# Lookup table prepared by GpSimd, maxima turned by quarter-column products, and a new order of steps and banks

### Which function is being tuned?

```python
x = x + tanh(g_xattn[0]) * L0_xattn(layernorm(x), ctx, mask, mask, Wq, bq, Wk, bk, Wv, bv)  # 16 heads of 8, softmax over 256 keys
x = x + tanh(g_ffn[0]) * L0_ffn(layernorm(x), w_r, b_r, w1, b1, w2, b2)    # router keeps half of the rows; gelu; 256 -> 1024 -> 256
x = x + tanh(g_xattn[1]) * L1_xattn(layernorm(x), ctx, ctx, gamma)          # 8 heads of 16, no projections
x = x + tanh(g_ffn[1]) * L1_ffn(layernorm(x), lut, gate_idx, up_idx, down_idx)

def L1_ffn(x, lut, gate_idx, up_idx, down_idx):      # lut has 16 entries
    h = silu(x @ lut[gate_idx].T) * (x @ lut[up_idx].T)   # 688 x 256 indices each
    return h @ lut[down_idx].T
```

### What does the change do?

The step `table` moves from VectorE's list to GpSimd's, between `idx.1.0` and `idx.2.0`; its operation that scales and adds in one becomes two (eleven operations in all). A turn makes, for each half, four products of 32 columns of the maxima with the identity, in place of one transpose. `evq0.0.0` and the ramp masks of chunks 3, 7 and 8 move from ScalarE to VectorE. On GpSimd `swap` moves behind the first `pow`, and `widen.0.1`, which waits for `v1`, ahead of `idx.8.0` and `join0.0.0`. The step `y` waits for the keys as well. The order of steps and the banks of all the engines but SyncE are new, with 16 warm-up products in place of 11.

```diff
     "pe": """
-        warm.68.0@0 warm.77.0@1 mrow.0.0@2 projk.0.0@6 projq.0.0@7 val0.0.0@6 projq.1.0@3 warm.62.0@4 selk0.0.0@2 selq0.0.0@5 projk.1.0@1 selq0.0.1@0
-        selk0.0.1@7 warm.33.0@4 max0.0.0@2 max0.0.1@0 selq0.1.0@5 warm.38.0@4 selk0.1.0@7 selq0.1.1@2 selk0.1.1@5 turn0.0.0@0 val0.1.0@4 max0.0.2@2
-        max0.0.3@6 lut.0.0@1 lut.0.1 lut.0.2 exp0.0.0@4 exp0.0.1@6 max0.0.4@2 lut.0.3 turn0.0.1@5 lut.1.0@0 max0.0.5@2 exp0.0.2@4 max0.0.6@6 lut.1.1
...
+        warm.33.0@5 warm.16.0@6 warm.8.0@2 warm.78.0@5 warm.20.0@6 warm.66.0@6 warm.40.0@2 warm.72.0@4 warm.58.0@7 warm.46.0@7 mrow.0.0@3 warm.32.0@2
+        projk.0.0@1 projq.0.0@2 projk.1.0@0 selk0.0.0@6 selq0.0.0@0 projq.1.0@4 val0.0.0@3 max0.0.0@0 max0.0.1@6 selk0.1.0@2 selk0.1.1@3 selq0.1.0@1
+        selq0.0.1@4 selk0.0.1@5 selq0.1.1@7 turn0.0.0@1 lut.0.0@6 max0.0.2@4 exp0.0.0@0 max0.0.3@2 lut.0.1 lut.0.2 lut.0.3 lut.1.0@5 val0.1.0@4
+        max0.0.4@2 max0.0.5@0 exp0.0.1@6 lut.1.1 lut.1.2 turn0.0.1@2 lut.1.3 lut.2.0@4 max0.0.6@2 exp0.0.2@6 lut.2.1 turn0.0.2@0 lut.2.2 lut.2.3
...
     "act": """
-        zeros.0.0 ctx.0.0 first.0.0 ctx.1.0 zeros.0.1 mtake.0.0 zeros.0.2 khigh.0.0 qhigh.0.0 qhigh.1.0 evk0.0.0 evq0.0.0 evq0.0.1 khigh.1.0 evk0.0.1
-        value0.0.0 evq0.1.0 evk0.1.0 evq0.1.1 evk0.1.1 value0.1.0 mask.0.3 exp0.0.0 exp0.0.1 mask.1.3 place.0.0 exp0.0.2 mask.2.3 place.1.0 exp0.0.3
-        place.2.0 mask.3.3 exp0.0.4 gates.0.0 exp0.0.5 exp0.0.6 place.3.0 exp0.0.7 keys.0.0 mask.4.3 take0.0.0 take0.0.1 place.4.0 mask.5.3 exp0.1.0
...
+        zeros.0.2 ctx.0.0 first.0.0 ctx.1.0 zeros.0.0 zeros.0.1 mtake.0.0 khigh.0.0 qhigh.0.0 khigh.1.0 evk0.0.0 gates.0.0 qhigh.1.0 value0.0.0
+        evk0.1.0 evk0.1.1 evq0.1.0 evq0.0.1 evk0.0.1 mask.0.3 exp0.0.0 evq0.1.1 place.0.0 mask.1.3 value0.1.0 exp0.0.1 mask.2.3 exp0.0.2 place.1.0
+        place.2.0 exp0.0.3 exp0.0.4 exp0.0.5 place.3.0 exp0.0.6 exp0.0.7 mask.4.3 take0.0.0 take0.0.1 exp0.1.0 place.4.0 exp0.1.1 mask.5.3 exp0.1.2
...
     "dve": """
-        blank.0.0 cols.0.0 stats.0.0 stats.1.0 scale.0.0 place.0.0 scale.1.0 ktake.0.0 maskrows.0.0 krest.0.0 qrest.0.0 table.0.0 qrest.1.0 ktake.1.0
-        mask.0.0 krest.1.0 max0.0.0 max0.0.1 mask.0.1 mask.0.2 add0.0.0 max0.0.2 max0.0.3 mask.1.0 mask.1.1 max0.0.4 add0.0.1 mask.1.2 mask.2.0
...
+        blank.0.0 cols.0.0 stats.0.0 place.0.0 scale.0.0 stats.1.0 ktake.0.0 maskrows.0.0 krest.0.0 qrest.0.0 ktake.1.0 scale.1.0 evq0.0.0 krest.1.0
+        qrest.1.0 max0.0.0 max0.0.1 mask.0.0 mask.0.1 mask.0.2 add0.0.0 mask.1.0 max0.0.2 mask.1.1 max0.0.3 mask.1.2 mask.2.0 max0.0.4 max0.0.5
+        add0.0.1 mask.2.1 mask.2.2 max0.0.6 add0.0.2 mask.3.0 mask.3.1 max0.0.7 mask.3.2 mask.3.3 add0.0.3 mask.4.0 max0.1.0 max0.1.1 max0.1.2
+        add0.1.2 add0.1.3 mask.7.0 divide0.0.0 mask.7.1 maskany.0.0 mask.7.2 divide0.0.1 mask.7.3 stats.0.1 mask.8.0 mask.8.1 scale.0.1 mask.8.2
+        mask.8.3 divide0.1.0 divide0.1.1 stats.1.1 router.0.0 scale.1.1 router.1.0 router.0.1 y.0.0 stats.0.2 scale.0.2 router.1.1 max1.0.0 max1.0.1
...
     "pool": """
-        ident.0.0 clear.0.0 swap.0.0 idx.0.0 pow.0.0 pow.1.0 idx.1.0 ones.0.0 widen.0.0 idx.2.0 idx.3.0 idx.4.0 idx.5.0 idx.6.0 idx.7.0 join0.0.0
-        idx.8.0 pow.0.1 join0.1.0 pow.1.1 bias.0.0 pow.0.2 widen.0.1 bias.1.0 pow.1.2 join1.0.0 pow.0.3 pow.1.3""",
+        ident.0.0 clear.0.0 ones.0.0 idx.0.0 pow.0.0 swap.0.0 pow.1.0 idx.1.0 table.0.0 idx.2.0 idx.3.0 idx.4.0 idx.5.0 widen.0.0 idx.6.0 idx.7.0
+        widen.0.1 idx.8.0 join0.0.0 pow.0.1 join0.1.0 pow.1.1 bias.0.0 pow.0.2 bias.1.0 pow.1.2 join1.0.0 pow.0.3 pow.1.3""",
...
                     pe.wait_ge(ident_set, 2)
                     pe.wait_ge(maxima_ready[i][b], 2 * k + 2)
                     for s in range(HALVES):
-                        last = nc.tensor.transpose(o[:, 128 * s:128 * s + 128], mxw[i][:, (NB * b + k) if i else k, s, :], ident[:, :])
+                        for j in range(4):
+                            last = mm(o[32 * j:32 * j + 32, 128 * s:128 * s + 128],
+                                      mxw[i][:, (NB * b + k) if i else k, s, 32 * j:32 * j + 32], ident[:, :])
                     last.then_inc(shift_turned[i][b], 1)
...
-                elif name == "table":
-
-                    dve.wait_ge(tables_loaded, 16)
-                    nc.vector.tensor_scalar(ramp[:, :], entry[:, RAMP:RAMP + 1], -1.0, 1.0, ALU.mult, ALU.add).then_inc(ramp_ready, 1)
...
                     dve.wait_ge(mlp0_ready, b + 1)
                     dve.wait_ge(bias_kept, b + 1)
+                    dve.wait_ge(keys_ready, 3)
                     nc.vector.scalar_tensor_tensor(out=x2[:, b, :], in0=bank("down0", b, 0)[:, 0:T], scalar=tgs[:, b:b + 1], in1=yb[:, b, :],
                                                    op0=ALU.mult, op1=ALU.add).then_inc(mlp0_added, 1)
...
+                elif name == "table":
+
+                    pool.wait_ge(tables_loaded, 16)
+                    nc.gpsimd.tensor_scalar(ramp[:, :], entry[:, RAMP:RAMP + 1], -1.0, 1.0, ALU.mult, ALU.add).then_inc(ramp_ready, 1)
+                    nc.gpsimd.tensor_copy(coef[:, :], lut).then_inc(coef_ready, 1)
+                    pool.wait_ge(near_loaded, 32)
+                    pool.wait_ge(coef_ready, 2)
+                    last = coef[:, RAMP:RAMP + 1]
+                    nc.gpsimd.tensor_scalar(last, near[:, 0, RAMP:RAMP + 1], -2.0, None, ALU.mult).then_inc(coef_ready, 1)
+                    pool.wait_ge(coef_ready, 3)
+                    nc.gpsimd.tensor_tensor(last, last, lut[:, RAMP:RAMP + 1], ALU.add).then_inc(coef_ready, 1)
+                    pool.wait_ge(coef_ready, 4)
+                    nc.gpsimd.tensor_tensor(last, last, near[:, 1, RAMP:RAMP + 1], ALU.add).then_inc(coef_ready, 1)
+                    pool.wait_ge(coef_ready, 5)
+                    nc.gpsimd.tensor_copy(pieces[:, :, 0], coef[:, :]).then_inc(pieces_ready, 1)
+                    pool.wait_ge(pieces_ready, 1)
+                    nc.gpsimd.tensor_tensor(rest[:, 0, :], coef[:, :], pieces[:, :, 0], ALU.subtract).then_inc(pieces_ready, 1)
+                    pool.wait_ge(pieces_ready, 2)
+                    nc.gpsimd.tensor_copy(pieces[:, :, 1], rest[:, 0, :]).then_inc(pieces_ready, 1)
+                    pool.wait_ge(pieces_ready, 3)
+                    nc.gpsimd.tensor_tensor(rest[:, 1, :], rest[:, 0, :], pieces[:, :, 1], ALU.subtract).then_inc(pieces_ready, 1)
+                    pool.wait_ge(pieces_ready, 4)
+                    nc.gpsimd.tensor_copy(pieces[:, :, 2], rest[:, 1, :]).then_inc(pieces_ready, 1)
+                    pool.wait_ge(pieces_ready, 5)
+                    nc.gpsimd.tensor_tensor(table[:, :, :], eye32.unsqueeze(1).to_broadcast([128, LG * PIECES, 32]),
+                                            pieces[:, :, :].rearrange("p k c -> p (k c)").unsqueeze(2).to_broadcast([128, LG * PIECES, 32]),
+                                            ALU.mult).then_inc(table_ready, 1)
```

More of the change, by code:

```diff
@@ L127 @@
     "pe": """
-        warm.68.0@0 warm.77.0@1 mrow.0.0@2 projk.0.0@6 projq.0.0@7 val0.0.0@6 projq.1.0@3 warm.62.0@4 selk0.0.0@2 selq0.0.0@5 projk.1.0@1 selq0.0.1@0
-        selk0.0.1@7 warm.33.0@4 max0.0.0@2 max0.0.1@0 selq0.1.0@5 warm.38.0@4 selk0.1.0@7 selq0.1.1@2 selk0.1.1@5 turn0.0.0@0 val0.1.0@4 max0.0.2@2
-        max0.0.3@6 lut.0.0@1 lut.0.1 lut.0.2 exp0.0.0@4 exp0.0.1@6 max0.0.4@2 lut.0.3 turn0.0.1@5 lut.1.0@0 max0.0.5@2 exp0.0.2@4 max0.0.6@6 lut.1.1
-        lut.1.2 lut.1.3 lut.2.0@1 lut.2.1 max0.0.7@4 max0.1.0@6 exp0.0.3@2 lut.2.2 lut.2.3 turn0.0.2@0 turn0.0.3@5 pv0.0.0@4 exp0.0.4@0 max0.1.1@6
@@ L132 @@
[L132 to L139, removed]
@@ L140 @@
-        turn1.1.1@2 den1.0.0@6 exp1.1.2@2 exp1.1.3@4 pv1.1.0@0 pv1.1.1 warm.60.0@5 turnx3.0.0@4 up1.0.0@2 up1.0.1@4 up1.0.2@7 up1.0.3@3 up1.0.4@2
-        down1.0.0@6 turnx3.1.0@1 down1.0.1 up1.0.5@3 up1.1.0@1 up1.1.1@0 down1.0.2 down1.0.3 up1.1.2@1 down1.1.0@2 down1.0.4 down1.1.1 down1.1.2
-        up1.1.3@5 up1.1.4@4 up1.1.5@0 down1.1.3 down1.0.5 down1.1.4 down1.1.5""",
-    "act": """
-        zeros.0.0 ctx.0.0 first.0.0 ctx.1.0 zeros.0.1 mtake.0.0 zeros.0.2 khigh.0.0 qhigh.0.0 qhigh.1.0 evk0.0.0 evq0.0.0 evq0.0.1 khigh.1.0 evk0.0.1
-        value0.0.0 evq0.1.0 evk0.1.0 evq0.1.1 evk0.1.1 value0.1.0 mask.0.3 exp0.0.0 exp0.0.1 mask.1.3 place.0.0 exp0.0.2 mask.2.3 place.1.0 exp0.0.3
-        place.2.0 mask.3.3 exp0.0.4 gates.0.0 exp0.0.5 exp0.0.6 place.3.0 exp0.0.7 keys.0.0 mask.4.3 take0.0.0 take0.0.1 place.4.0 mask.5.3 exp0.1.0
[L147 to L150, removed]
@@ L151 @@
-    "dve": """
-        blank.0.0 cols.0.0 stats.0.0 stats.1.0 scale.0.0 place.0.0 scale.1.0 ktake.0.0 maskrows.0.0 krest.0.0 qrest.0.0 table.0.0 qrest.1.0 ktake.1.0
-        mask.0.0 krest.1.0 max0.0.0 max0.0.1 mask.0.1 mask.0.2 add0.0.0 max0.0.2 max0.0.3 mask.1.0 mask.1.1 max0.0.4 add0.0.1 mask.1.2 mask.2.0
[L154 to L160, removed]
@@ new lines @@
```

(30 more changed lines are left out.)

### Where does the old version spend its time?

How to read it: one execution, slowest core, us unless ns; L and a number is a source line. 1 busy time by engine, 2 the same in 40 slices (tenths; PEclk the granted TensorE clock), 3 DMA queues, 4 the chain that set the end, 5 groups by cost and what they waited for, 6 DMA issues and landing times.

```text
span 117.8 us, 3150 instructions; the slowest of 8 cores (114.8 to 117.8 us)
## 1 busy us (share of the span) xinstructions
PE 108.5 (92%) x1231; PEld 75.6 (64%) x1231; DVE 89.0 (76%) x180; ACT 76.7 (65%) x123; POOL 19.3 (16%) x47
## 2 busy tenths in 40 slices
PE   2499999999969969999999999999999998999990
PEld 0158996556535525645549689888685655999960
DVE  5988699999999838999979958198697577822141
ACT  7662899898938967999999870345561965342120
POOL 7898000000000031000050140700100210100000
PEclk9999999999999999999999999999999999999999
DMA  3999999999999815200000000000000000000002
GB/s 61 190 108 129 143 154 173 166 164 171 178 319 279 315 44 90 49 0 6 6 0 0 6 3 0 0 0 0 6 0 0 0 6 0 0 6 0 0 0 89
DMA packets 4255, 8.42 MB, mean 71 GB/s; under 512 B 657, under 2 KB 2577, under 8 KB 4242
## 3 DMA queue, kind: packets, MB, share of 16 engines
q0 software_dynamic: 1296, 4.26, 24.4%
q1 hardware_dynamic: 2514, 3.50, 9.4%
q10 hardware_dynamic: 432, 0.46, 2.2%
HBM read 12.22 MB, written 0.26 MB: 106 GB/s over the span
## 4 chain that ended last, share of the span: by engine, by line
PE 90%; DVE 2%; DMA 2%; issue 2%; SPq 1%; ACT 0%
PE psum L457 85%; PE psum L551 3%; DMA mrow_row<-in_mrow 2%; DVE mxw L922 1%; SPq L432 1%; PE psum L612 1%; DVE ctx L994 0%; DVE att L1004 0%; PE psum L641 0%; DVE stat L804 0%; PE psum L607 0%; ACT xT L773 0%; DVE mv L806 0%; DVE rstd L808 0%
## 5 line engine op out<-in xcount | busy, mean ns | idle before, releaser
L922 DVE TENSOR_REDUCE mxw<-psum 128x4 f32<-128x1024 f32 x24 | 28.6, 1219 | 3.5 <-PE psum L457 3.5
L752 ACT ACTIVATE P<-psum 128x1024 f32<-128x1024 f32 x24 | 23.8, 1030 | 6.4 <-PE psum L457 6.2
L457 PE MATMUL psum<-masks,table 128*32 128x512 bf16 (+2 forms) x432 | 24.7, 359 | 1.1 <-issue 1.1
L913 DVE TENSOR_SCALAR masks<-idx,tables 128x2048 bf16<-128x2048 bf16 (+2 forms) x27 | 18.2, 697 | 2.5 <-PE psum L457 2.4
L457 PEld LDWEIGHTS psum<-masks,table 128*32 128x32 bf16 x432 | 10.8, 96 | 10.8 <-issue 2.3
L735 ACT ACTIVATE masks<-idx,ramp 128x2048 bf16<-128x2048 bf16 (+2 forms) x9 | 16.6, 1847 | 0.5 <-PE psum L457 0.5
L457 PE MATMUL psum<-P,V 128*32 128x256 f32 x192 | 12.4, 383 | 0.0
L1022 POOL TENSOR_TENSOR rstd<-rstd,mhalf 128x1 f32<-128x1 f32 x8 | 4.8, 598 | 39.5 <-DVE rstd L808 39.5
L777 ACT ACTIVATE idx<-psum,later 128x128 f32<-128x128 f32 x16 | 4.7, 368 | 7.1 <-PE psum L457 7.1
L1066 POOL TENSOR_TENSOR att<-att,kf 128x256 f32<-128x256 f32 x3 | 2.2, 727 | 42.1 <-ACT kf L766 42.1
L787 ACT ACTIVATE th<-psum 128x128 f32<-128x128 f32 (+1 forms) x12 | 3.3, 276 | 7.8 <-PE psum L457 7.1
(11 more groups left out here) (146 smaller groups left out, 187.6 us busy)
## 6 DMA issues: line engine op xcount, KB each, us to landing
idx<-in_indices POOLq DMA_DIRECT2D x6, 512.0 KB, 14.2
w<-in_L_ffn_w SPq DMA_DIRECT2D x2, 1024.0 KB, 12.4
idx<-in_indices POOLq DMA_DIRECT2D x2, 352.0 KB, 14.0
V<-in_v SPq DMA_DIRECT2D x1, 512.0 KB, 15.0
idx<-in_indices POOLq DMA_DIRECT2D x1, 384.0 KB, 5.2
later<-in_later SPq DMA_DIRECT2D x1, 324.5 KB, 8.1
xin<-in_x SPq DMA_DIRECT2D x2, 128.0 KB, 3.2
ctx<-in_ctx ACTq DMA_DIRECT2D x2, 128.0 KB, 4.2
```

Of the source, the lines that this page charges most:

```text
L457: return nc.tensor.matmul(o, l, r, start=start, stop=stop, skip_group_check=True)
L752: nc.scalar.activation(to, score_banks(name, b, k).rearrange("p j n -> p (j n)"), ACT.Exp, scale=L.scale).then_inc(probs_ready[i][b], 1)
L913: nc.vector.tensor_scalar(to, index, entry[:, k:k + 1], None, ALU.is_equal).then_inc(index_masks_ready["dve"], 1)
L922: nc.vector.tensor_reduce(to, score_banks(name, b, k).rearrange("p j (s t) -> p j s t", s=HALVES), AX.X, ALU.max, negate=True).then_inc(ma ...
```

### What were the times without the change?

| | before |
|---|---|
| median of three runs | 121.66 us (121.29 to 122.97) |
| profiled execution: time, span of the slowest core (core 5) | 119.63 us, 117.8 us |
| spans of the 8 cores | 114.8 to 117.8 us |
| busy: PE, DVE, ACT, POOL | 108.5 (92%), 89.0 (76%), 76.7 (65%), 19.3 (16%) us |
| chain that ended last | PE 90%, DVE 2%, DMA 2%, issue 2% |
| ramp mask on ACT, mask on DVE (128x2048 bf16), mean of one | 1847 ns, 697 ns |
| value products, 128x32 weights on 128x256 fp32 | 192, 12.4 us busy |
| PE busy from 30 to 50 us, from 50 to 70 us | 18.05 us, 20.00 us |

### Faster or slower?

New time over old: 1.0364, so slower.

| | before | after |
|---|---|---|
| median | 121.55 us (121.19 to 122.97, 5 runs) | 124.49 us (123.29 to 126.84, 5 runs) |
| ratio | 1 | 1.0364, 95% interval 1.0286 to 1.0442 |
| profiled execution: time, slowest span | 119.63 us, 117.8 us | 126.84 us, 125.1 us (core 1) |
| median of the 8 spans | 115.7 us | 120.8 us |
| spans of cores 0 and 4 (clock 1.000 in both) | 114.8, 115.2 us | 119.5, 118.8 us |

The kernel became slower.

The account below looks back on a forecast made before the run. TensorE was taken to bound the kernel, with 90% of the span in the chain of waits. The sum was 121.66 - 1.0 (table) + 0.5 (masks) - 0.5 (order) = 120.66 us, say 120.7 us, range 118.6 to 122.7 us.

Parts of the forecast that it names:

- the step that was called near neutral: TensorE's turns: two transposes of 273 ns against two groups of four products at 65 ns, 0.5 us per turn, about the same.
- The removal from VectorE: Start of the kernel: of 2.4 us of table work taken off VectorE, 1 us gained, one query eviction moved to VectorE included.
- Three ramp masks from ScalarE to VectorE: VectorE's full stretch: three masks at about 0.7 us each add 2.1 us there, giving back up to 0.5 us.
- Table on GpSimd: GpSimd: ten small operations at about 0.5 us and one large, about 6.5 us with waits, ending near 16 us; has slack.
- late index copies: Six index copies start near 16 us, not 8.02 us; transfers run dry some 4 us, expected covered by the masks' slack.
- The other side of the forecast: VectorE and TensorE wait for chunks 2 to 5, about 3 us reach the end: 124.5 us; slower by over 2%: 0.14.
- The order: TensorE between 30 and 50 us: the new order may close some of 2 us of idle time, 0.5 us gained.

### Why was the prediction wrong?

The forecast was 120.7 us; the kernel took 124.49 us against 121.55 us, a ratio of 1.0364 (1.0286 to 1.0442). The main cause is the step that was called near neutral: a turn by quarter-column products in place of two transposes. The products alone in the kernel before made it slower by 2.65% (1.34 to 3.97%), and with the transposes put back into the changed kernel the loss fell to 1.33% (0.21 to 2.45%). Two terms that were counted as gains, 1 us for taking the table from VectorE and 0.5 us for the new order, did not come either.

**The turn, the step that failed.** The prediction set a transpose of 273 ns, twice per turn, against eight quarter products at 65 ns each: 0.5 us on either side. The 273 ns is how long one instruction is under way, and the 65 ns is what one record of the value products adds to TensorE's busy time; the two were compared as if they were the same thing. The 65 ns is moreover half a product, as each of the 96 value products has two records among the 192. Taken alike, as busy time, 24 transposes were 4.5 us, 0.375 us per turn, and the 96 quarter products, which the trace keeps as 192 records too, 7.5 us, 0.625 us per turn: 3.0 us over twelve turns, on an engine that carries 90% of the chain of waits. Three turns in a row say the same, 0.72 us with transposes against 1.45 us with the products. Whole-width ordinary products in the kernel before were also busy for 7.5 us, in 48 records, with a ratio of 1.0157 (1.0004 to 1.031), so the split is not what raised the busy time. An ordinary fp32 product stands in the trace twice, a transpose once. In the changed kernel, on a core with the full clock in both profiles, TensorE worked 2.0 us more and idled 1.6 us more behind the first 12 us, which makes the 3.6 us by which that core's span grew (115.2 to 118.8 us).

The Trainium skill, page "TensorE: Matmul & The Clock Gate", section "Part 4: PE-mode transpose", describes a transpose as a matmul with a mode of its own against the identity, seen at about 275 ns in a kernel, in a passage on bf16. The trace of this fp32 kernel agrees: 273 ns, and one record where the same operands without the mode make two.

**What was not in the sum: instructions.** TensorE has 168 matrix instructions more for the turns. It stops at times in the middle of a step with no semaphore that holds it, beside the transfer of a page of its instructions (16 KB) while the DMA engines are busy; that it waits for this page is inferred. In the profile the wait stands as "issue". At about 33 us it was 0.6 to 1.2 us on every core before; it was 2.1 to 2.9 us on five of the eight cores after, 1.5 to 2.4 us with the products alone, and 0.90 to 1.5 us with the transposes put back. Since the slowest core is the metric, it adds to the products. The slowest core of the profile after had a second wait of 1.89 us, behind which its granted clock was 0.50 from 44 to 46 us. With the weight loads moved some 7 us later (issued at 35.3 us), in the hope of shortening the wait, the kernel took 127.87 us: the wait remained, and one of 1.5 to 3.2 us was added on every core where the weights now flowed. On a core with the full clock in both profiles these waits grew by 2.9 us and the span by 3.1 us, so they reach the end. How much of the 3.6% is the wait and how much the longer work of the products was not separated.

The Trainium skill, page "Runtime: NRT & Kernel Launch", section "Instruction fetch mechanics", has the sequencer fetch blocks of 16 KiB ahead, the cost of a boundary "mostly hidden". The size agrees (ten transfers of instructions, 0.16 MB, on the slowest core before); if the waits are these fetches, the hiding did not hold here, with 0.4 to 2.9 us before and after.

**The removal from VectorE: 1 us.** This gain did not come. With the table moved alone the first reduction of maxima started at 13.9 us on the same core as before: VectorE idled where it had made the table, as the reduction hung on other engines. In the changed kernel it does start 1.1 us sooner (12.8 us), with the first scores placed earlier in TensorE's new order and a query eviction on VectorE; but the first turn starts at 16.4 us in both, as the new order has six selections of strips between the first scores and that turn, where the old one had four.

**Three ramp masks from ScalarE to VectorE: 0.5 us lost.** No run tried them alone. ScalarE had 6 us less to do, which shortened nothing. With the transposes put back TensorE waited 1.0 us for maxima from VectorE, where it had waited 0.2 us before; that is near the forecast loss, but the order of VectorE's steps changed too.

**Table on GpSimd, and late index copies.** Ten small operations were put at 0.5 us and the end at 16 us; they took 0.18 to 0.33 us each on core 4, and the table was ready at 12.2 us. The price had come from the sum of four copies, 1.96 us, of which one alone lasted 1.44 us and the others 0.23 us each; the minimum and median of the group would have shown it. The index copies behind it were issued from 12.14 us and not from 16 us, so transfers lacked little (DMA share 0.82 between 12 and 15 us on core 4, against 1.05), and VectorE waited for no chunk. The other side of the forecast, 124.5 us by late index copies, had the right time by luck: its reason did not occur. The table moved alone gave a ratio of 0.9934 (0.9675 to 1.0194): no difference that could be measured.

**The order: 0.5 us gained.** This gain did not come. It was to be taken from the 2 us of idle time between 30 and 50 us, and on the core that was read all of it was the wait put down to "issue" (0.89 and 1.07 us), which no order of steps was shown to close. With the transposes put back, the changed kernel was still 1.33% slower than before, and a core with the full clock reached the transposes behind the second normalization at 59.8 us against 57.9 us and ended at 117.1 us against 115.2 us. Behind the first 12 us its TensorE was busy as long as before (99.2 against 99.0 us) and idle longer (5.9 against 4.2 us), 0.8 us of it in waits for maxima. Which part of the rest, the order, the moved masks or the table (whose own interval reaches 1.0194), makes this 1.33% was not tried and stays open.

### What carries over to other kernels?

Compare instructions of a pipelined engine by what each adds to its busy time, or from start to next start, never by their duration: 273 ns on both sides hid a factor of 1.67 in busy time, and of 2 in a row. Keep fp32 transposes in their own form. On TensorE count instructions as well as columns where transfers fill the DMA engines, and look for "issue" in its waits before adding any. Before counting idle time as a gain, read what ended it. Taking work from an engine gains nothing at a step that waits for others: here VectorE idled where it had made the table.

### What did the runs show of the hardware?

- An fp32 product has two records in the trace and a transpose one: 24 transposes of 128x128 were 4.5 us busy, 24 ordinary products of the same operands 7.5 us, 96 quarter products 7.0 to 7.5 us. In a row, a turn takes 0.24 us with transposes and 0.48 us with either form of product. Splitting into four column groups neither cost nor saved busy time.
- TensorE stood idle for up to 3.2 us in the middle of a step, with no semaphore that held it, while the DMA engines were busy; in the trace this is put down to "issue". That it lacked a page of instructions (16 KB) is inferred.
- Behind such a hole the granted clock fell on some cores: with the loads moved later, core 0 stood idle from about 45.5 to 48.4 us, was granted 1.00 (2.4 GHz) up to 48 us and 0.50 (1.2 GHz) from 48 to 54 us. With the transposes put back, two cores had a hole of 1.51 us at about 33 us and a mean granted clock of 0.57 and 0.60 from 34 to 38 us, and were the slowest, 120.0 and 119.2 us against a median of 117.7 us. After, two other cores kept 1.00 behind holes of 2.69 and 2.14 us, so the length of the hole alone does not decide it.
- GpSimd's operations on 128x1 to 128x4 took 0.18 to 0.33 us on core 4 (up to 0.51 us on another core), against 0.14 to 0.28 us on VectorE on core 4 before; the one on 128x384 took 0.83 us (1.05 and 1.08 us on two cores) against 0.56 us.
